# Routed feed-forward: spacing GpSimd's row transfers by landings in place of additions

### Which function is being tuned?

```python
x = x + _L0_attn_a_ref(_layernorm(x, axis=-1), ...)
x = x + _L0_ffn_ref(_layernorm(x, axis=-1), ...)
x = x + _L0_attn_b_ref(_layernorm(x, axis=-1), ...)
x = x + _L0_ffn_ref(_layernorm(x, axis=-1), ...)

# _L0_ffn_ref: H, I, E, TOP_K = (256, 176, 16, 6)
shared_out = _silu_and_mul(xf @ shared_w1.T) @ shared_w2.T
probs = jax.nn.softmax(logits.astype(jnp.float32), axis=-1)
routing_weights, selected = jax.lax.top_k(probs, TOP_K)
...
gate_up = jnp.einsum('th,eoh->teo', xf, w1)
act = _silu_and_mul(gate_up)
moe_out = jnp.einsum('te,tei,ehi->th', combine, act, w2)
return (moe_out + shared_out).reshape(B, S, Hd)
```

### Which lines change?

The addition behind each transfer goes. Ahead of each transfer GpSimd waits until the last but one has landed, whichever kind it was. So that each wait has a semaphore that tells which transfer has landed, the semaphores of the scatters and of the gathers are doubled, for even and odd `k`; the other engines that wait for a whole group or set now wait for both.

```diff
-        spaced = sb("spaced", [P, P])
...
-        s_rows = [sem(f"f_rows{i}") for i in range(4)]
-        s_sc = [sem(f"f_sc{g}") for g in range(len(GROUPS))]
-        SCATTERED = [16 * TOPK * B * len(tiles) for tiles in GROUPS]
+        s_rows = [[sem(f"f_rows{i}_{k}") for k in range(2)] for i in range(4)]
+        s_sc = [[sem(f"f_sc{g}_{k}") for k in range(2)] for g in range(len(GROUPS))]
+
+        def scattered(engine, g):
+
+            for k in range(2):
+                engine.wait_ge(s_sc[g][k], 16 * TOPK // 2 * B * len(GROUPS[g]))
...
-            def space():
-
-                spaces[0] += 1
-                if spaces[0] > 1:
-                    pool.wait_ge(s["space"], spaces[0] - 1)
-                pool.tensor_tensor(spaced[:], ident[:], ident[:], ALU.add).then_inc(s["space"], 1)
+            flown = []
+
+            def two_in_flight(signal, value):
+
+                if len(flown) >= 2:
+                    pool.wait_ge(*flown[-2])
+                flown.append((signal, value))
...
                 for k in range(TOPK):
+                    two_in_flight(s_sc[g][k % 2], 16 * (TOPK // 2 * local(q, b) + k // 2 + 1))
                     at = idx[:, g % 3, local(q, b), k:k + 1]
                     pool.indirect_dma_start(xs[g % 3][0:NBK[g] * P, :], bass.IndirectOffsetOnAxis(at, 0), xn(q)[:, b, :],
-                                            None).then_inc(s_sc[g], 16)
-                    space()
+                                            None).then_inc(s_sc[g][k % 2], 16)
...
                 for k in range(TOPK):
+                    two_in_flight(s_rows[j % 4][k % 2], 16 * (TOPK // 2 * (j // 4) + k // 2 + 1))
                     at = idx[:, g % 3, local(q, b), k:k + 1]
                     pool.indirect_dma_start(rowset(q, b)[:, k, :], None, ys[g % 3][0:NBK[g] * P, :],
-                                            bass.IndirectOffsetOnAxis(at, 0)).then_inc(s_rows[j % 4], 16)
-                    space()
+                                            bass.IndirectOffsetOnAxis(at, 0)).then_inc(s_rows[j % 4][k % 2], 16)
```

More of the change, by code:

```diff
@@ L1114, in feed_forward @@
         names = """const made wh wl taps_in taps_a taps_v taps_d taps_p stat eps root xn lgc sm ex mask rank idx tb tab
-                   t x g sg m a ah al d y link sum1 lags conv silu sum3 more zero minus norm space""".split()
+                   t x g sg m a ah al d y link sum1 lags conv silu sum3 more zero minus norm""".split()
         s = {n: sem("f_" + n) for n in names}
@@ L1185, in block_rows @@
                 if i == 0:
-                    sp.wait_ge(s_sc[g], SCATTERED[g])
+                    scattered(sp, g)
                 if r >= NXI:
@@ L1304, in root @@
                 pool.tensor_tensor(minus, minus, r, ALU.mult).then_inc(s["root"], 1)
-            spaces = [0]
-            def space():
-                spaces[0] += 1
-                if spaces[0] > 1:
-                    pool.wait_ge(s["space"], spaces[0] - 1)
-                pool.tensor_tensor(spaced[:], ident[:], ident[:], ALU.add).then_inc(s["space"], 1)
+            flown = []
[3 more added lines that the diff above has]
+                flown.append((signal, value))
             def scatter(q, b):
@@ L1332, in gather @@
                         for i in (1, 2):
-                            pool.wait_ge(s_sc[i], SCATTERED[i])
+                            scattered(pool, i)
                 if j >= 4:
@@ L1407, in norm @@
                         for p in [p for p in (*range(4), *range(NT, q + NT)) if p % 5 == (q + NT) % 5][-1:]:
-                            act.wait_ge(s_sc[GROUP[p]], SCATTERED[GROUP[p]])
+                            scattered(act, GROUP[p])
                             act.wait_ge(s["t"], XIX(S_LAST[p]) + 1)
@@ L1624, in add_rows @@
                         dve.wait_ge(s_ysh[q % 2], 16 * (q // 2 + 1))
-                    dve.wait_ge(s_rows[j % 4], 16 * TOPK * (j // 4 + 1))
+                    for k in range(2):
+                        dve.wait_ge(s_rows[j % 4][k], 16 * TOPK // 2 * (j // 4 + 1))
                 if part == 3:
```

### What does the profiler show before the change?

The page is one execution under the profiler, slowest core; times in us unless marked ns, Lnnn a source line. Parts: engine busy times, 40 slices in busy tenths (PEclk is TensorE's granted clock), DMA queues, the critical chain, the costliest instruction groups (busy, mean ns, idle before and its releaser), DMA issues.

```text
span 2183.9 us, 44148 instructions
## 1 busy us (share of the span) xinstructions
PE 1991.9 (91%) x11870; PEld 1395.1 (64%) x11870; DVE 1419.2 (65%) x3810; ACT 1226.2 (56%) x3036; POOL 1454.2 (67%) x2052
## 2 busy tenths in 40 slices
PE   5888999899885999999999999999999499999995
PEld 4444544544334777777777776777777377777774
DVE  4767788787875776444675787647775164666656
ACT  2565676676754565555566565645656255555542
POOL 1434455454662888888730887888778588858757
PEclk8797898899986999999999999999999799999998
DMA  4296678655606545666654666536656356767633
GB/s 114 37 242 132 194 213 192 157 121 95 119 11 174 178 154 196 203 202 198 190 165 146 192 201 198 182 121 186 196 179 203 112 183 197 223 213 212 194 94 100
DMA packets 262467, 361.47 MB, mean 166 GB/s; under 512 B 51552, under 2 KB 226976, under 8 KB 261536
## 3 DMA queue, kind: packets, MB, share of 16 engines
q1 hardware_dynamic: 224608, 256.35, 41.8%
q0 software_dynamic: 36864, 100.71, 14.4%
q10 hardware_dynamic: 768, 1.57, 0.5%
HBM read 209.34 MB, written 180.22 MB: 178 GB/s over the span
## 4 chain that ended last, share of the span: by engine, by line
PE 53%; POOL 7%; DVE 4%; issue 3%; ACT 1%; DMA 1%; DVEq 0%; SPq 0%; ACTq 0%; POOLq 0%
PE ffn_psum L1761 28%; PE ffn_psum L1790 14%; PE ffn_psum L1770 5%; PE ffn_psum L1729 5%; POOL xs L1323 2%; POOL rows L1338 2%; POOL spaced L1313 2%; PE ffn_psum L1742 0%; DVE ysh_sb L1634 0%; DVE al L1534 0%; DMA xin<-xs 0%; DVE acc L1634 0%; DVE ac L1529 0%; PE ffn_psum L1806 0%; ACT xn L1411 0%
## 5 line engine op out<-in xcount | busy, mean ns | idle before, releaser
L1761 PE MATMUL ffn_psum<-w,xt 128*128 (+1 forms) x2152 | 740.4, 467 | 14.6 <-issue 14.1
L1338 POOL DMA_INDIRECT rows<-ys,idx x384 | 376.4, 980 | 157.7 <-DMA ys<-yo 95.6
L1761 PEld LDWEIGHTS ffn_psum<-w,xt 128*128 128x128 f32 x2152 | 369.2, 192 | 147.7 <-issue 34.5
L1790 PE MATMUL ffn_psum<-wd,ah 128*128 (+1 forms) x1806 | 447.2, 316 | 7.4 <-DVE al L1534 6.1
L1364 ACT ACTIVATE sg<-ffn_psum 128x176 f32<-128x176 f32 x602 | 191.1, 317 | 457.3 <-PE ffn_psum L1761 342.8
L1534 DVE TENSOR_TENSOR al<-ffn_psum,ah 128x256 fp32r<-128x256 f32 x602 | 254.3, 422 | 220.1 <-ACT ah L1371 131.6
L470 DVE TENSOR_TENSOR a<-a 128x1024 f32<-128x1024 f32 (+2 forms) x304 | 328.6, 1105 | 101.1 <-ACT a L366 100.5
L366 ACT ACTIVATE a<-attn_psum 128x1024 f32<-128x1024 f32 (+1 forms) x320 | 290.6, 942 | 127.4 <-PE attn_psum L690 126.8
L1313 POOL TENSOR_TENSOR spaced<-f_ident 128x128 f32<-128x128 f32 x768 | 334.1, 435 | 18.8
L1323 POOL DMA_INDIRECT xs<-xn,idx x288 | 293.0, 1017 | 80.4 <-issue 46.9
L1790 PEld LDWEIGHTS ffn_psum<-wd,ah 128*128 128x128 f32 x1806 | 302.0, 191 | 29.0 <-issue 11.7
(11 more groups left out here) (193 smaller groups left out, 2675.3 us busy)
## 6 DMA issues: line engine op xcount, KB each, us to landing
xin<-xs SPq DMA_DIRECT2D x474, 128.0 KB
ys<-yo SPq DMA_DIRECT2D x474, 128.0 KB
acc<-x SPq DMA_DIRECT2D x24, 512.0 KB
qt<-by_head SPq DMA_DIRECT2D x42, 256.0 KB, 8.7
kt<-by_head SPq DMA_DIRECT2D x42, 256.0 KB, 8.8
xs<-x SPq DMA_DIRECT2D x3, 2944.0 KB, 20.1
by_head<-sq SPq DMA_DIRECT2D x14, 512.0 KB, 5.4
by_head<-cs SPq DMA_DIRECT2D x14, 512.0 KB, 6.8
```

The lines of the kernel that those rows point to most:

```text
L1338: pool.indirect_dma_start(rowset(q, b)[:, k, :], None, ys[g % 3][0:NBK[g] * P, :], bass.IndirectOffsetOnAxis(at, 0)).then_inc(s_rows[j % 4 ...
L1761: last = pe.matmul(GU(n)[:, 0:wide], x[:, k * P:(k + 1) * P], of(k), start=k == 0, stop=k == KE - 1)
L1790: last = pe.matmul(Y(m), a[:, part * P:part * P + P], of(i), start=opens and j == 0, stop=closes(n) and j == len(terms) - 1, skip_group_ch ...
```

### How fast was the old version?

| | |
|---|---|
| measured time, median of 3 | 2186.51 us (2183.97 to 2187.57) |
| span of the profiled execution | 2183.9 us |
| TensorE (PE) busy | 1991.9 us, 91% |
| GpSimd (POOL) busy | 1454.2 us, 67% |
| VectorE (DVE) busy | 1419.2 us, 65% |
| ScalarE (ACT) busy | 1226.2 us, 56% |
| scatters, L1323, 384 in two groups; the larger, x288 | 293.0 us, mean 1017 ns |
| gathers, L1338, x384 | 376.4 us, mean 980 ns |
| additions behind them, L1313, x768 | 334.1 us, mean 435 ns |
| queue of the row transfers (q0): 100.71 MB | 14.4% of 16 engines' span |
| DMA share, 900 to 1025 / 1695 to 1719 / 2097 to 2174 us | 0.61 / 0.21 / 0.37 |

### Faster or slower?

Change in run time: +1.2%.

The changed kernel takes 2210.91 us (median of 4 runs, 2205.5 to 2224.26) beside 2186.68 us of the kernel before: ratio 1.0124, 95% interval 1.0091 to 1.0158, so slower by 24 us (the two medians alone give 1.0111; the ratio is taken over all runs). The profiled execution is the longest of the four (span 2222.4 us), and 7.9 us of its distance to the profile before lie ahead of the first row transfer (712.45 us before, 720.36 us after), in the attention, which the change doesn't touch; in the six other profiles of this study that start lies anywhere from 708 to 729 us. The profiles are therefore compared from the first transfer on.

A forecast was written before the change was run, and what follows sets the result against it. Most of the routed stage was taken as TensorE-bound, with the end hanging twice on GpSimd. Scatters +14 and -4, tail up to +15 and new slot waits 20 made together +45 us: 2230 us, between 2164 and 2295.

The forecast's parts named there:

- landing sets the distance: GpSimd's row transfers: the period becomes half the time from start to landing, with some 0.16 us for the restart.
- the tail: Last 48 gathers, on which the end hangs: lose up to 0.31 us each, together up to +15 us.
- the scatters' share: Scatters ending TensorE's long wait: about 43 beside busy TensorE, +14 us; 15 in its pause, -4 us.
- Two landings under traffic: Scatter at 1024.51, 3.67 us, and gather at 2164.13, 3.58 us: periods of 1.92 and 1.87 us.
- The early transfers: Some 200 transfers from 712 to 1024 us come later by up to 66 us.
- new waits for slots: TensorE, whose order is fixed, waits anew for slots because early transfers come later: estimated at 20 us.
- VectorE stays off the path: Routed stage: VectorE and ScalarE were not to be on the path to the end; no time was counted for them.
- the additions saved are worth nothing: Additions removed behind GpSimd's transfers: no gain by themselves.
- the two places where the end seems to hang: GpSimd's transfers before TensorE's 28.9 us wait for slots, and the last 48 gathers.

### Why the kernel got slower, and where the prediction was right and wrong

**The main cause.** Two transfers in flight are too few for the time that a gather needs to land, 3.1 us in the median after the change, where the trace tells it (a scatter 2.6 us). A gather cost GpSimd 1.60 us with the addition behind it and 1.85 us with the wait for the last but one, a scatter 1.63 us both times. With the wait on the gathers alone the kernel was slower by 1.6% (2214.76 beside 2178.42 us, ratio 1.012 to 1.020); with the wait on the scatters alone it was not slower (ratio 0.995 to 1.001); with three in flight in place of two a gather cost 1.52 us and the kernel was faster than before by 1.6% (ratio 0.980 to 0.987). That last kernel differs from the changed one in depth alone. In the chain of work that ended last, landings of transfers have 43% of the span after the change, 1% before it and 2% with three in flight. The measured loss of the change is 24 us (2186.68 to 2210.91).

**Right: landing sets the distance, and it is longer under traffic.** The prediction took half the time from start to landing, 1.29 us for scatters where little else moves and 1.9 us beside a busy TensorE. Measured in front of TensorE's long wait for slots: 1.32 us where the DMA share was 0.24 and, in a stretch of 18 scatters beside a busy TensorE, 2.01 us (DMA share 0.69; over all 30 scatters ahead of the last of GpSimd's layer-norm steps, one such step included, 1.90 us). For gathers it took 1.46 to 1.87 us; they cost 1.74 us in the tail and 1.85 us on average. The direction, slower, came out as this rule has it, but by the gathers; most of the forecast sum hung on the scatters. The Trainium skill, page "DMA: Bandwidth & Descriptors", section "Anatomy of one DMA — SWDGE (gpsimd) path", gives a transfer issued by GpSimd about 2.0 us and its bytes over 436 GB/s, as an estimate 2.3 us for these 128 KB, mostly completion; the trace before agrees for a scatter with little else about (2.41 us) and has more for the last gather (2.75 us) and under traffic (3.58 and 3.67 us).

**Wrong: the scatters' share.** Two landings under traffic were taken for the rule, and the scatters on the chain to TensorE's long wait were to cost 10 us more (43 at +0.33, 15 at -0.3). The trace before has 54 there and not 58, 38 ahead of TensorE's pause and 16 in it; two of GpSimd's layer-norm steps (`root`) stand among them. The 54 took 90.8 us before and 89.3 us after: the 30 up to the last `root` lose 4.8 us, 0.16 each (52.3 to 57.1 us), and the 24 behind it, most of them in TensorE's pause, win 6.3 us (36.7 to 30.4); the `root` between takes 1.8 us both times. Over all 384 scatters loss and win cancel. The early transfers were to come up to 66 us late by 1024 us; it was 13 us (the first 192 scatters took 312.1 us from first to last before, 325.4 us after). With the addition kept and the wait put in on top, a scatter did cost more, 1.81 us, and the kernel was slower by 5.0% (2284.51 us, ratio 1.046 to 1.054): where scatters do come further apart they seem to cost time, but in the change they didn't.

**Wrong in size: the tail.** Up to 15 us more were forecast for the last 48 gathers, at 1.87 us each; they came every 1.74 us and took 81.6 in place of 75.3 us, +6.3 us.

**Left out: the other 336 gathers.** The sum priced gathers in the tail alone. Of the profile's loss of 30.7 us behind the first transfer, 20.7 us lie between the end of TensorE's long wait and the tail; the last 180 gathers took 360.2 us from first to last, before 338.5 us.

**Wrong: the place of the new waits.** The prediction said that late transfers open about 20 us of new waits for slots, and that VectorE stays off the path. TensorE's long wait for slots stayed (28.9 to 28.1 us). The new waits were for `al`, an operand that VectorE makes for TensorE (6.1 to 37.0 us), because VectorE works in a fixed order and stood at gathered rows that had not landed (8.8 to 64.4 us) with `al` behind them. That these waits are one place of the loss and not its source was seen when VectorE's sums were put later in its order: the waits for `al` fell to 6.9 us, the wait for slots rose to 47.4 us, and the time was 2208.51 us, as much above the kernel before (ratio 1.007 to 1.017) as without. In that profile the part behind the long wait was nearly as short as before the change (465.7 beside 460.5 us, after it 487.5), and the part ahead of it 9.0 us longer.

**The sum.** 2230 us were predicted, 2210.91 measured: 24 us of the 43 us forecast. The terms that were too large, the scatters (+10, measured -1.5) and the tail (+15, measured +6.3), make 20 us of the difference. That the rest comes out near the measured time is in part luck: the 20 us of new waits were estimated for slots that slower scatters would bring late, and what was lost instead, about as much in the profile, was lost to late gathers, by another engine.

**Open.** How the 24 us of the median divide among the stretches can't be told, as the one profile of the changed kernel is of its longest run. Why a gather takes longer to land than a scatter of the same 128 KB was not tried. That the new order of VectorE gave back a part of the loss is not excluded: its ratio may be as low as 1.0066, and its one profile has 14.3 us of loss behind the first transfer. And part of what three in flight won over the kernel before may come from the missing additions themselves: VectorE's sums of gathered rows into `ysh_sb` took 573 ns each beside them, 480 ns after the change and 478 ns with three in flight. That the additions saved are worth nothing, as the prediction had it, is thus not shown.

### What carries over to other kernels?

Before an engine is made to wait for landings, take the time from start to landing from the trace, in a busy and in a quiet stretch and for each kind of transfer, and divide by the depth: if the quotient is above the distance that the old pacing gave, the wait is a brake, and one more in flight was the remedy here (from 1.2% slower to 1.6% faster). Price it for every transfer, not only for those at the two places where the end seems to hang. Look then at who consumes the transfers: an engine with a fixed order that comes to a late one holds up whatever stands behind it. Moving that work moved the wait here, and the measured time stayed.

### What was not expected of the hardware?

Gathers and scatters of the same size land differently with two in flight: 1.32 us of distance for scatters around TensorE's pause, 1.74 us for gathers in the tail (DMA share 0.24 and 0.34), and in the median 2.6 and 3.1 us from issue to landing, where the trace tells it. GpSimd goes on 0.30 us after a transfer when another follows that need not wait, and 0.16 us after an addition, so that transfers without addition and wait stand 1.25 us apart and not the 1.15 us that 0.97 + 0.16 would give. And an addition of 0.41 us put back behind each transfer, in a loop that was already waiting for landings, cost 3.3% (2284.51 beside 2210.91 us, on another chip; 1.0498 over 1.0124 by the ratios is 3.7%). The additions on GpSimd also went with slower work on VectorE: the sums into `ysh_sb` took 573 ns beside them, 480 ns without and 559 ns with them put back behind the wait.
